# Three waits in GpSimd's list of a recurrent kernel

### What does this kernel compute?

```python
def cell(h, x):                                  # GRU, 32 steps
    i_r, i_z, i_n = split(x @ W_ih + b_ih)
    h_r, h_z, h_n = split(h @ W_hh + b_hh)
    r, z = sigmoid(i_r + h_r), sigmoid(i_z + h_z)
    n = tanh(i_n + r * h_n)
    return (1 - z) * n + z * h
...
def _derivative(q, p, drive, coupling, bias):    # four times a step
    i_couple = tanh(q) @ coupling.T
    dq = q - q ** 3 / 3.0 - p + drive + i_couple + bias
    dp = EPSILON * (q + ALPHA - BETA * p)
...
q_next = clip(q + DT / 6 * (dq1 + 2 * dq2 + 2 * dq3 + dq4), -20, 20)   # p likewise
x = x + gru_states(x)
x = x + q_states(drive=x)
```

### What was edited?

GpSimd waits at three more places of each step: ahead of its first instruction for the split of the first stage, ahead of the sums with `sq0` for the split of the second stage, and ahead of the addition of q0 into the output (with the GRU's blend behind it) for the split of the third. In the last pass the third wait isn't reached.

```diff
             def body(i, before_last_gru=False, last_gru=False, last=False):
                 first = i == 1
+                pool.wait_ge(t2_ready[0], i)
                 if not (first or last_gru or last):
 
                     pool.tensor_tensor(xlo(i + 1), xs(i + 1), xhi(i + 1), ALU.subtract).then_inc(xlo_ready, 1)
@@ -274,6 +275,7 @@
                     if first and s == 2:
                         pool.wait_ge(g0_sdrive, 1)
                     pool.tensor_tensor(base[s][0][:, :], sp0[s][:, :], sdrive[:, :], ALU.add).then_inc(base_ready[s][0], 1)
+                pool.wait_ge(t2_ready[1], i)
                 for s in (2, 3):
                     pool.wait_ge(base_ready[s][0], i)
                     pool.wait_ge(sq0_ready[s], i)
@@ -284,6 +286,7 @@
 
                 pool.wait_ge(pq0_ready, i)
                 pool.tensor_tensor(pacc[0][:, :], pacc0[:, :], pq0[:, :], ALU.add).then_inc(pacc_ready[0], 1)
+                pool.wait_ge(t2_ready[2], i)
                 if not first:
                     add_q0(i)
 
```

### What does the profiler show before the change?

How to read it: one execution, slowest core, us unless ns; L and a number is a source line. 1 busy time by engine, 2 the same in 40 slices (tenths; PEclk the granted TensorE clock), 3 DMA queues, 4 the chain that set the end, 5 groups by cost and what they waited for, 6 DMA issues and landing times.

```text
span 172.6 us, 10928 instructions
## 1 busy us (share of the span) xinstructions
PE 144.4 (84%) x4100; PEld 127.6 (74%) x4100; DVE 144.4 (84%) x815; ACT 137.7 (80%) x776; POOL 127.5 (74%) x422
## 2 busy tenths in 40 slices
PE   0178999989998999999989998999999989999742
PEld 0167887877887888788878887878888878778632
DVE  2397888888898888988988888889988888889873
ACT  5677788878887888888878888888888878888860
POOL 3955777787777777877776778778777778777750
PEclk9999998555555555855555558576585585856755
DMA  3960000000000000000000000000000000000000
GB/s 70 340 268 4 8 11 13 11 13 11 13 4 10 11 13 11 15 11 11 5 12 11 10 13 13 11 11 11 8 11 11 13 10 11 13 11 6 11 8 15
DMA packets 5963, 4.66 MB, mean 27 GB/s; under 512 B 5012, under 2 KB 5140, under 8 KB 5912
## 3 DMA queue, kind: packets, MB, share of 16 engines
q1 hardware_dynamic: 5912, 3.98, 7.8%
HBM read 2.93 MB, written 1.05 MB: 23 GB/s over the span
## 4 chain that ended last, share of the span: by engine, by line
PE 63%; DVE 15%; ACT 12%; issue 6%; DMA 2%; SPq 1%; DVEq 0%
PE ps_c_other L311 21%; PE ps_c_first L311 20%; PE ps_r L311 10%; ACT t L455 10%; PE ps_z L311 5%; DVE ps_q_odd L559 5%; PE ps_h L311 5%; DVE ps_q_even L559 4%; DMA wih<-wih_dram 2%; PE ps_r L317 1%; DVE wih L559 1%; DVE qraw L559 1%; DVE cub L559 1%; DVE q L562 1%; ACT wih L443 0%
## 5 line engine op out<-in xcount | busy, mean ns | idle before, releaser
L311 PE MATMUL ps_c_other<-t,cp 128*128 128x32 bf16 (+1 forms) x768 | 40.0, 189 | 7.9 <-ACT t L455 7.5
L311 PE MATMUL ps_c_first<-t,cp 128*128 128x32 bf16 (+1 forms) x768 | 37.3, 189 | 8.6 <-ACT t L455 7.7
L311 PEld LDWEIGHTS ps_c_other<-t,cp 128*128 128x128 f16 x768 | 29.7, 104 | 16.4 <-ACT t L455 11.1
L311 PEld LDWEIGHTS ps_c_first<-t,cp 128*128 128x128 f16 x768 | 29.1, 104 | 16.1 <-ACT t L455 11.3
L569 DVE TENSOR_TENSOR t<-t 128x64 f16<-128x64 f32 x128 | 34.0, 265 | 7.4 <-ACT t L455 6.3
L276 POOL TENSOR_TENSOR base<-sp,sdrive 128x64 f32<-128x64 f32 x64 | 19.2, 320 | 22.1 <-ACT sp L443 22.1
L311 PE MATMUL ps_r<-xhl,wih 128*128 128x32 f16 x384 | 15.5, 188 | 9.1 <-DVE wih L559 9.1
L455 ACT ACTIVATE t<-ps_q_odd 128x64 f32<-128x64 f32 x64 | 14.3, 223 | 9.8 <-DVE ps_q_odd L559 9.6
L559 DVE SCALAR_TENSOR_TENSOR ps_q_odd<-ps_c_first,cub 128x64 f32<-128x64 f32 x64 | 14.9, 232 | 6.5
L311 PE MATMUL ps_r<-h,whh 128*128 128x32 f16 x384 | 20.1, 185 | 0.0
L311 PEld LDWEIGHTS ps_r<-xhl,wih 128*128 128x128 f16 x384 | 12.8, 104 | 9.2 <-issue 7.5
(11 more groups left out here) (96 smaller groups left out, 436.9 us busy)
## 6 DMA issues: line engine op xcount, KB each, us to landing
out_dram<-outb SPq DMA_DIRECT2D x32, 32.0 KB, 1.7
x<-x_dram SPq DMA_DIRECT2D x1, 928.0 KB, 7.2
wih<-wih_dram SPq DMA_DIRECT2D x2, 384.0 KB, 3.6
whh<-whh_dram SPq DMA_DIRECT2D x2, 384.0 KB, 5.1
coup<-coup_dram SPq DMA_DIRECT2D x1, 256.0 KB, 5.5
x<-x_dram SPq DMA_DIRECT2D x1, 96.0 KB, 2.2
h<-cond_dram SPq DMA_DIRECT2D x1, 32.0 KB, 1.7
brow<-biases_dram SPq DMA_DIRECT2D x1, 12.0 KB
```

Of the source, the lines that this page charges most:

```text
L311: return pe.matmul(ps[:, half * B : (half + 1) * B], w[:, k, tile * P : (tile + 1) * P], mov, start=start, stop=True, skip_group_check=True)
```

### How long did it take before?

| | before |
|---|---|
| time, median of 3 runs | 174.6 us (174.46 to 175.08) |
| profiled execution, its own time | 174.35 us |
| its span in the trace | 172.6 us |
| TensorE (PE) busy | 144.4 us (84%) |
| VectorE (DVE) busy | 144.4 us (84%) |
| ScalarE (ACT) busy | 137.7 us (80%) |
| GpSimd (POOL) busy | 127.5 us (74%) |
| chain that ended last | PE 63%, DVE 15%, ACT 12%, issue 6% |

### What was predicted before the run?

The prediction took a chain through all engines, 32 steps of about 4.87 us, as the bound; 0.3 plus 0.15 us, 0.45 us in some 30 steps, gave 13.5 us on 174.6: 188 us, range 182.5 to 193.

### Did it help?

Slower: a run takes 10.3% more time than it did.

| | before | after |
|---|---|---|
| time, median | 174.75 us (174.46 to 175.08, 4 runs) | 192.84 us (191.97 to 193.05, 4 runs) |
| span of the profiled execution | 172.6 us | 191.3 us |
| granted TensorE clock, mean | 0.653 | 1.000 |
| PE / DVE / ACT / POOL busy | 144.4 / 144.4 / 137.7 / 127.5 us | 150.5 / 144.3 / 138.5 / 127.0 us |

The ratio is 1.1025 (95% interval 1.0985 to 1.1065), 18.1 us more. Every engine carries out the same instructions, and VectorE, ScalarE and GpSimd are busy within 1 us of what they were; on them the added time is idleness. TensorE shows 6.1 us more for the same 4100 matmuls. The clock is the mean of the profiled execution. From one `qraw` to the next a step takes 4.874 us on average before and 5.454 us after, 0.58 us more; a typical step takes 4.85 and 5.44 us.

The account below looks back on a forecast made before the run.

Parts of the forecast that it names:

- the two paths that the prediction named: Third wait delaying GpSimd's blend, 0.3 us per step; second wait delaying VectorE's third-stage seed and advance, 0.15 us per step.
- The blend starts 0.75 us late: Third wait: h-n on GpSimd starts 0.75 us late, less 0.44 us slack before TensorE takes h's low part: 0.3 us per step.
- The 0.44 us: Claimed slack between the end of h's low part at 102.19 and TensorE taking it at 102.63.
- The second wait costs 0.15 us a step: First-stage squares' base terms wait for the second split; third-stage seed moves 99.61 to 99.97, advance behind it: 0.15 us per step.
- The first wait is covered by the second: First wait delays two early base additions on GpSimd by 0.3 us, which the second wait covers; nothing added.
- The strongest way to the other side: Both delays vanish in larger slack, a split takes 0.22 us, not 0.36: 170.4 us; chance of faster 0.03.

### Why was the prediction right, and which of its sizes were off?

The forecast was 188 us with a range of 182.5 to 193; 192.84 us was measured, 0.16 us inside the upper end. The direction was right, and the two paths that the prediction named are in the traces. Of its three terms the largest was too small, the second too large and the third, put at nothing, was not nothing. The forecast was 0.45 us a step, 0.59 us was measured.

**The main cause of the loss is the third wait, which puts the blend of the GRU behind the split of the third stage.** Without any added wait h-n starts 0.42 us before that split's end; with the wait it starts 0.36 us after it. The chain h-n, product, h, drive on GpSimd, then the copies of drive on ScalarE, ends so late that VectorE's seed for the next step's first coupling product starts 2.19 us after the split's end, not 1.70: 0.49 us of the 0.59. With the third wait alone the kernel took 192.05 us against 174.6 before; with the wait moved behind the one addition that stood between it and the blend, 183.78 us.

- *"The blend starts 0.75 us late, 0.44 us of slack take it up, 0.3 us a step remain."* The delay was 0.78 us. The slack was read as the time for which TensorE leaves the low part of h lying. It was the wrong reader: TensorE's products of h were held by ScalarE's copy of h (9.0 us in all with the three waits), and the next step by VectorE's seed, which waits for the copies of drive. The seed had 0.29 us of slack and slipped by 0.49 us. ScalarE's tanh of the new q, which the prediction also named, had 0.39 us and slipped by 0.39. The kernel with the wait one instruction later gives the same two slacks: delay 0.50 us, seed 0.21 us late, tanh 0.11. So the term was mis-sized by 0.19 us. The 0.44 us themselves mix two views: the start of 102.63 comes from the chain that ended last, which counts a product only from the end of the one before; in the timeline TensorE starts the products with that low part at 102.47, 0.28 us after it was ready.
- *"The second wait costs 0.15 us a step, through the seed of the third stage."* The path is there, but it is worth 0.09 us: from the second to the third split a step takes 1.35 us, before 1.26. The prediction kept that split's end where it was; in fact the split shrinks from 0.36 to 0.22 us as soon as the sums wait for it, and they start that much earlier. The second wait alone took 180.67 us, 0.20 us for a typical step: there the later list of GpSimd also slows VectorE's seed for the next step (0.33 us instead of 0.22), and the first split comes 0.15 us later; 0.04 us come back elsewhere. That this is the same 0.20 us by which the full change lengthens the step behind the tanh of the new q (3.03 to 3.23 us) is chance.
- *"The first wait is covered by the second."* This step failed. The wait does delay the base sums by 0.25 us, and the second wait covers that; but it also moves GpSimd's two first additions. With the first wait alone the kernel took 172.87 us, 1.7 us less than before (ratio 0.989, 0.987 to 0.991); and with the first wait taken out of the full change, 194.93 us, 2.1 us more. It keeps those additions from running beside VectorE's seed and clip of q (the clip takes 0.19 us, not 0.31) and puts one of them beside the first cube of the step (0.35 us, not 0.22).
- *What the sum didn't have: the third wait's own second price.* With the third wait alone the seed is not only late but takes 0.31 us instead of 0.22, beside those additions, and the step is as long as with all three (5.44 us) although no seed waits for a base sum. In the full change the first wait removes this and the second puts its 0.09 us in its place. So the prices don't add: 17.4 and 6.1 us for the third and second wait alone would give 198.1 us, and 194.93 was measured for the two.
- *The strongest way to the other side, that the splits get shorter and the delays vanish in slack,* came true in its first half: the second stage's split went from 0.36 to 0.22 us in a typical step. With the second wait in place that gain is already inside the 0.09 us, as the base sums start at that split's end: against a kernel with the first and third wait, 186.25 us, where the split is short anyway, the second wait costs 0.21 us a step. With the first wait alone little stood against the gain and the kernel was faster.

That the time fell inside the range is in part luck: 0.19 us too little on the blend, 0.06 us too much on the second wait and nothing for what runs side by side.

A lost clock played no part: in the profiled executions the mean granted clock went up from 0.653 to 1.000 while the kernel became slower. Four executions of the kernel with the third wait alone show the same with nothing else changed: 191.92 us at 1.000, and 191.55, 192.18 and 192.33 us at 0.556 to 0.557.

On the additions beside VectorE's work, the Trainium skill (SBUF — State Buffer, "Who interferes with whom") says that a VectorE instruction with two SBUF inputs contends with a GpSimd instruction that reads SBUF, through a read interface that the two share. The traces agree for such instructions: the seed (p and sdrive, both in SBUF) went from 0.22 to 0.31 us, the second stage's split takes 0.22 us alone and 0.35 to 0.36 us beside the base sums, the first cube (`sq` and `q` in SBUF) from 0.22 to 0.35 us once an addition ran beside it, while q's advances, with one input in PSUM, kept their 0.21 to 0.23 us throughout. Running beside each other isn't enough, though: in the kernel before, the seed took its 0.22 us although it started 0.24 us behind the first addition (0.31 us long). The clip, which has one input, grew as well, from 0.19 to 0.31 us.

### What carries over to other kernels?

A wait that only fixes the order on an engine "off the critical path" costs its delay less the slack of the tightest reader of what follows. Measure that slack at every reader of the chain: here it was 0.29 us at VectorE's seed, 0.39 us at ScalarE's tanh, and the 0.44 us read from TensorE's row stood for neither. Put short work that nobody waits for ahead of the wait. Delays on VectorE and GpSimd don't add: each moves which instructions run side by side, so look at the durations of their neighbours too, and try each wait by itself: of the three here one was worth having. And cut the step in more than two places before a term is called confirmed: two parts of 0.20 us here were made of different things.

### What did the runs show of the hardware that was not expected?

TensorE's granted clock made no difference here. Windows of the kernel before and of the kernel after (stretch us, length, then busy us and instructions of PE, PEld, DVE, ACT and POOL, granted clock, DMA share, GB/s):

```profile
80.00:100.00 20.00, 18.31 (x526) 16.30 (x523) 17.48 (x102) 16.54 (x98) 15.50 (x54) 0.50 0.05 11
```

```profile
80.00:100.00 20.00, 17.20 (x479) 15.38 (x478) 15.49 (x92) 15.43 (x92) 13.68 (x47) 1.00 0.04 9
```

At the lower of the two levels (0.50 of full speed, 1.2 GHz) and at the upper one (1.00, 2.4 GHz), twelve matmuls of 32 columns with their weight loads took the same time, and one started 27 ns behind the other at both. The timelines of before and of after, the z gate's products:

```profile
98.42 0.48 PE L311 MATMUL ps_z<-h,whh 128*128 128x32 f16 x12
```

```profile
97.31 0.48 PE L314 MATMUL ps_z<-h,whh 128*128 128x32 f16 x12
```

In these two stretches TensorE was busier in the kernel before (18.31 us of 20 against 17.20) and had the lower clock. This doesn't make the higher clock a property of the idler kernel: its mean was 1.000 in all four executions with all three waits, but with the third wait alone it was 1.000 in one execution and 0.556 to 0.557 in three, at the same time. What decides between the two is not shown here.

The Trainium skill (TensorE: Matmul & The Clock Gate, "What's actually happening") says that the low clock is the default and that activity releases it. By that rule the busier kernel should have the higher clock at least as often; the two windows here show the reverse, and the measurement decides for them; that one kernel ran at both levels shows that more than the kernel decides it.
